# One-hot placing of the value rows, early expert weights, stepwise reload, wide logits and a shorter top-2 selection in a four-layer attention and feed-forward kernel

### What is the reference?

```python
# outer attentions (first and last layer): 16 heads of 16 features over 77 context rows
q = (layernorm(x) @ Wq + bq); k = ctx @ Wk + bk; v = ctx @ Wv + bv
x = x + softmax(mask(q @ k.T * scale)) @ v @ Wo + bo        # by head
...
# second layer's feed-forward: 8 experts, the two most probable of each token
p = softmax(layernorm(x) @ router_w.T)
x = x + sum over the top 2 experts e: p[e] * (gelu(layernorm(x) @ w1[e].T) @ w2[e].T)
...
# third layer: transformer block on the context, then experts that each choose 1024 tokens
p = softmax(layernorm(x) @ wg)
```

### Which lines change?

Five things change. In the outer attentions the values are formed once per batch as rows (77 x 256), and a one-hot matmul with a periodic identity places them in the 10 pieces, both batches at a time. In both routers the logits are formed with the experts on the output partitions, 512 tokens at a time, copied by ScalarE and transposed back. The selection of two experts is two rounds of a maximum over 8 in place of all 64 comparisons. Placing values are made in quarters beside the lanes. The first two tiles' weights are loaded and the first rows are gathered within the dispatch block, and x comes back in eight transfers that the transformer block waits for by pairs. One addition on GpSimd in the transformer block moves ahead of a wait.

```diff
 top2_experts / dispatch_to_tiles
+            sp.wait_ge(experts_ready, 1)
+            for j in range(2):
+                load_weights(sp, j)
             sp.wait_ge(rows_stored, 64)
...
+            pool.wait_ge(rows_stored, 64)
+            pool.wait_ge(index_ready, 1)
+            gather_rows(0)
...
-            sp.wait_ge(experts_ready, 1)
-            for j in range(TILES):
-                e = sp.value_load(experts[0:1, j:j + 1], min_val=0, max_val=E - 1)
...
+            for j in range(2, TILES):
+                load_weights(sp, j)
             for n in range(2):
                 sp.wait_ge(added[n], 32 * len(range(n, TILES, 2)))
-            sp.dma_start(k.x[:], total[0:T, :].rearrange("(t p) d -> p t d", p=P)).then_inc(restored, 16)
-            sp.wait_ge(restored, 16)
+            for m in range(BT // DUO):
+                for b in range(B):
+                    ts = slice(b * BT + m * DUO, b * BT + (m + 1) * DUO)
+                    sp.dma_start(k.x[:, ts, :], total[0:T, :].rearrange("(t p) d -> p t d", p=P)[:, ts, :]
+                                 ).then_inc(k.x_back[m], 16)
...
             def first_moments(n):
+                dve.wait_ge(k.x_back[n - 1], 16 * B)
...
 both routers, TensorE
-            for g in range(NG):
-                if g + 1 < NG:
-                    turn(g + 1)
+            def by_expert(g):
                 pe.wait_ge(hT_ready, g + 1)
...
+                for kc in range(KC):
+                    ins = nc.tensor.matmul(ps[0:E, 5 + g % 2, :], rw[:, kc, :], hT[:, g % 2, kc, :],
+                                           start=(kc == 0), stop=(kc == KC - 1))
+                ins.then_inc(expert_psum, 1)
+
+            def by_token(g):
+                pe.wait_ge(expert_rows, g + 1)
                 for u in range(G):
                     t = g * G + u
-                    for kc in range(KC):
-                        ins = nc.tensor.matmul(ps_l[:, t * E:(t + 1) * E], hT[:, g % 2, kc, u * P:(u + 1) * P],
-                                               rw[:, kc, :], start=(kc == 0), stop=(kc == KC - 1))
-            ins.then_inc(logits_psum, 1)
+                    ins = nc.tensor.transpose(ps_l[:, t * E:(t + 1) * E], of_expert[:, g % 2, u * P:(u + 1) * P],
+                                              k.ident[0:E, 0:E])
+                ins.then_inc(logits_psum, 1)
...
 selection, VectorE
-            chain(nc.vector.tensor_tensor(view(same), other, mine, ALU.is_equal))
-            chain(nc.vector.tensor_tensor(view(more), other, mine, ALU.is_gt))
...
+            best(probs, sel)
+            chain(nc.vector.scalar_tensor_tensor(out=others[:], in0=sel[:], scalar=-4.0, in1=probs[:],
+                                                 op0=ALU.mult, op1=ALU.add))
+            chain.wait()
+            best(others, second)
...
 places, VectorE
             for q in range(PARTS):
-                ms = slice(q * part, (q + 1) * part)
+                ms, ts = slice(q * part, (q + 1) * part), slice(q * part % NT, q * part % NT + part)
+                chain(nc.vector.tensor_tensor(value[:, ms, 1, :], spread(places[:], 1, vs), spread(hi[:, ms], 2, vs),
+                                              ALU.is_equal))
                 nc.vector.tensor_tensor(lane[:, ms, :], spread(lanes[:], 1, [P, part, P]), spread(lo[:, ms], 2, [P, part, P]),
                                         ALU.is_equal).then_inc(lane_ready, 1)
...
 narrow_attention
-            def values(b, lo, hi):
-                pe.wait_ge(context_ready, KC)
-                for f in range(lo, hi):
+            def values():
+                for b in range(B):
+                    for kc in range(KC):
+                        ins = nc.tensor.matmul(ps[0:KEYS, V_BANK, b * D:(b + 1) * D], k.ctxT[:, kc, b * KEYS:(b + 1) * KEYS],
+                                               wv[:, kc, :], start=(kc == 0), stop=(kc == KC - 1))
+                ins.then_inc(v_psum, 1)
+
+            def values_in_place(half):
+                pe.wait_ge(periods_ready, 1)
+                pe.wait_ge(v_rows_ready, 1)
+                for f in range(half * HALF, (half + 1) * HALF):
                     rows, (h0, _) = rows_of(f), heads_of(f)
                     at, wide = f * P % KEYS, min(3, H - h0) * hd
-                    for kc in range(KC):
-                        ins = nc.tensor.matmul(ps[0:rows, VB_BANK[b], f * 3 * hd:f * 3 * hd + wide],
-                                               context[:, kc, b, at:at + rows], wv[:, kc, h0 * hd:h0 * hd + wide],
-                                               start=(kc == 0), stop=(kc == KC - 1))
+                    ins = nc.tensor.matmul(placed(half)[0:rows, f % HALF, :, 0:wide],
+                                           periods[:].rearrange("n r m -> n (r m)")[:, at:at + rows],
+                                           v_rows[:, :, h0 * hd:h0 * hd + wide], start=True, stop=True)
                 ins.then_inc(vb_psum, 1)
...
             constants(pe)
             keys()
-            values(0, 0, HALF)
+            values()
             turn_rows(0)
-            values(0, HALF, FC)
+            values_in_place(0)
             queries(0)
-            values(1, 0, HALF)
+            values_in_place(1)
             turn_rows(1)
-            values(1, HALF, FC)
```

More of the change, by code:

```diff
@@ L1121, in top2_experts, with load_weights, gather_rows @@
         w1_in, w2_in = sb("w1_in", [P, 2, KC, HID]), sb("w2_in", [P, 2, HC, D])
+        hg = sb("hg", [P, 3, 2, D])
         experts_ready, index_ready = sem("experts_ready"), sem("index_ready")
         rows_stored = sem("rows_stored")
+        w1_loaded = [sem(f"w1_loaded{n}") for n in range(2)]
+        w2_loaded = [sem(f"w2_loaded{n}") for n in range(2)]
+        gathered = [sem(f"gathered{n}") for n in range(3)]
+        def load_weights(sp, j):
+            e = sp.value_load(experts[0:1, j:j + 1], min_val=0, max_val=E - 1)
+            if j >= 2:
+                sp.wait_ge(w1_hi_ready, j - 1)
+                sp.wait_ge(w1_lo_ready, j - 1)
+            sp.dma_start(w1_in[:, j % 2], i["L1_ffn_w1T"][bass.ds(e, 1)].rearrange("o (c p) j -> p (o c) j", p=P)
+                         ).then_inc(w1_loaded[j % 2], 16)
+            if j >= 2:
+                sp.wait_ge(w2_hi_ready, j - 1)
+                sp.wait_ge(w2_lo_ready, j - 1)
+            sp.dma_start(w2_in[:, j % 2], i["L1_ffn_w2T"][bass.ds(e, 1)].rearrange("o (c p) j -> p (o c) j", p=P)
+                         ).then_inc(w2_loaded[j % 2], 16)
+        def gather_rows(j):
+            for u in range(2):
+                nc.gpsimd.indirect_dma_start(
+                    out=hg[:, j % 3, u, :], out_offset=None, in_=rows,
+                    in_offset=bass.IndirectOffsetOnAxis(ap=index[:, 2 * j + u:2 * j + u + 1], axis=0)
+                ).then_inc(gathered[j % 3], 16)
         with ExitStack() as early:
             dispatch_to_tiles(nc, k, i, early, sem, ps, rows, total, experts, index, slot_gate,
-                              experts_ready, index_ready, rows_stored)
+                              experts_ready, index_ready, rows_stored, load_weights, gather_rows)
         w1_hi, w1_lo = sb("w1_hi", [P, 2, KC, HID], F32R), sb("w1_lo", [P, 2, KC, HID], F32R)
         w2_hi, w2_lo = sb("w2_hi", [P, 2, HC, D], F32R), sb("w2_lo", [P, 2, HC, D], F32R)
-        hg = sb("hg", [P, 3, 2, D])
         hT_hi, hT_lo = sb("hT_hi", [P, 2, KC, TILE], F32R), sb("hT_lo", [P, 2, KC, TILE], F32R)
@@ L1182, in gather @@
                     pool.wait_ge(hT_psum, j - 2)
[L1183 to L1187, removed]
+                gather_rows(j)
             def add(j):
@@ L1197, in add @@
                     ).then_inc(added[j % 2], 16)
[L1199 to L1202, removed]
+            gather(1)
+            gather(2)
             for j in range(TILES):
@@ L1358, in dispatch_to_tiles @@
     before_b = sb("before_b", [P, P], BF16)
-    more, same = sb("more", [P, NT, E * E]), sb("same", [P, NT, E * E])
-    rank, sel, picked = sb("rank", [P, NT * E]), sb("sel", [P, NT, E]), sb("picked", [P, (NT + 1) * E], BF16)
+    equal, others, second = sb("equal", [P, NT, E]), sb("others", [P, NT, E]), sb("second", [P, NT, E])
+    earlier = sb("earlier", [P, E])
+    sel, picked = sb("sel", [P, NT, E]), sb("picked", [P, (NT + 1) * E], BF16)
     lanes, places, tiles_i = sb("lanes", [P, P]), sb("places", [P, SLOTS]), sb("tiles_i", [P, TILES])
@@ L1438, in _ @@
             turn(0)
+            turn(1)
             pe.wait_ge(loaded, 48)
-            for g in range(NG):
-                if g + 1 < NG:
-                    turn(g + 1)
+            def by_expert(g):
                 pe.wait_ge(hT_ready, g + 1)
+                if g >= 2:
+                    pe.wait_ge(expert_rows, g - 1)
+                for kc in range(KC):
[4 more added lines that the diff above has]
+                pe.wait_ge(expert_rows, g + 1)
                 for u in range(G):
                     t = g * G + u
-                    for kc in range(KC):
```

(125 more changed lines are left out.)

63 lines of the change are left out of this document (30 added, 33 removed).

### What does the profiler show before the change?

One profiled execution on the slowest core, in us unless ns is written; L12 is line 12 of the kernel. 1 busy time (PEld: TensorE's weight loads), 2 busy tenths in 40 slices (PEclk: granted clock), 3 DMA queues, 4 the chain that ended last, 5 costly groups with the idle time before them and its releaser, 6 DMA issues. The chain is left out here.

```text
span 1747.8 us, 25282 instructions
## 1 busy us (share of the span) xinstructions
PE 1461.9 (84%) x9442; PEld 1234.9 (71%) x9442; DVE 1106.4 (63%) x2427; ACT 747.3 (43%) x1285; POOL 641.1 (37%) x436
## 2 busy tenths in 40 slices
PE   7998859998868999994798997656999999599854
PEld 5786658887658999994577775425887888568722
DVE  6675767886546767772656454475676675467578
ACT  2454534443116667661435433102334443044465
POOL 1452125566013556542122222104556555235200
PEclk9898889999869999997799998677999999699978
DMA  5000000000345777754100000404444433500001
GB/s 182 1 1 5 1 1 1 1 1 1 111 149 181 216 216 228 221 160 82 59 1 1 1 1 1 134 4 155 85 98 93 99 85 49 114 1 1 1 0 49
DMA packets 94064, 122.02 MB, mean 70 GB/s; under 512 B 12188, under 2 KB 79159, under 8 KB 93943
## 3 DMA queue, kind: packets, MB, share of 16 engines
q1 hardware_dynamic: 72823, 91.56, 16.3%
q0 software_dynamic: 21120, 28.85, 9.1%
HBM read 94.95 MB, written 25.43 MB: 69 GB/s over the span
## 5 line engine op out<-in xcount | busy, mean ns | idle before, releaser
L2480 POOL DMA_INDIRECT ch_total<-ch_y,ch_index x64 | 107.4, 1678 | 123.8 <-DVE ch_y L2663 108.8
L1194 POOL DMA_INDIRECT t_total<-t_y,t_index x46 | 100.0, 2175 | 138.6 <-DVE t_y L1315 128.6
L3466 POOL TENSOR_TENSOR L_s<-L_s,L_mx 128x1232 f32<-128x1232 f32 x32 | 76.5, 2389 | 141.9 <-DVE L_mx L3545 141.9
L736 PE MATMUL t_ps<-t_hT_hi,t_w_hi 128*128 128x256 f32 x368 | 106.8, 290 | 7.6 <-DVE t_w_lo L1303 6.0
L736 PE MATMUL ch_ps<-ch_hT_hi,ch_w_hi 128*128 128x512 f32 x256 | 104.7, 409 | 9.7 <-DVE ch_hid L2689 6.3
L2600 ACT ACTIVATE ch_silu<-ch_ps 128x512 f32<-128x512 f32 x64 | 38.3, 599 | 172.8 <-PE ch_ps L738 170.7
L736 PE MATMUL t_ps<-t_w_hi,t_act_hi 128*128 128x256 f32 x368 | 105.8, 288 | 0.0
L737 PE MATMUL t_ps<-t_hT_lo,t_w_hi 128*128 128x256 f32 x368 | 105.6, 287 | 0.0
L738 PE MATMUL t_ps<-t_hT_hi,t_w_lo 128*128 128x256 f32 x368 | 105.6, 287 | 0.0
L738 PE MATMUL t_ps<-t_w_hi,t_act_lo 128*128 128x256 f32 x368 | 104.1, 283 | 0.0
L737 PE MATMUL t_ps<-t_w_lo,t_act_hi 128*128 128x256 f32 x368 | 104.1, 283 | 0.0
(11 more groups left out here) (518 smaller groups left out, 4447.6 us busy)
## 6 DMA issues: line engine op xcount, KB each, us to landing
t_w_in<-in_L_ffn_w1T SPq DMA_DIRECT2D x23, 1024.0 KB, 4.9
t_w_in<-in_L_ffn_w2T SPq DMA_DIRECT2D x23, 1024.0 KB, 5.6
ch_w_in<-in_L_ffn_w SPq DMA_DIRECT2D x24, 512.0 KB, 3.7
x<-in_x SPq DMA_DIRECT2D x4, 512.0 KB, 5.0
t_total<-x SPq DMA_DIRECT2D x1, 2048.0 KB
t_rows<-t2d_h SPq DMA_DIRECT2D x1, 2048.0 KB
x<-t_total SPq DMA_DIRECT2D x1, 2048.0 KB, 8.1
tb_w<-in_L_xattn_w SPq DMA_DIRECT2D x2, 1024.0 KB, 9.7
```

What stands on the lines that cost most here:

```text
L736: nc.tensor.matmul(out, sh, mh, start=start, stop=False)
L1194: nc.gpsimd.indirect_dma_start(out=total, out_offset=bass.IndirectOffsetOnAxis(ap=index[:, 2 * j + u:2 * j + u + 1], axis=0), in_=y[:, j % ...
L2480: nc.gpsimd.indirect_dma_start(out=total, out_offset=at(s, u), in_=y[:, s % 2, u, :], in_offset=None, compute_op=ALU.add).then_inc(added[s ...
L3466: nc.gpsimd.tensor_tensor(s[:, n % G], s[:, n % G], spread(mx[:, n % G, :], 2, [P, H, KEYS]), ALU.subtract).then_inc(shifted, 1)
```

### How fast was the old version?

| What | Value |
|---|---|
| time, median of 3 runs | 1747.47 us (1746.74 to 1753.26) |
| the profiled execution's own time | 1749.65 us |
| its span in the profile | 1747.8 us |
| TensorE busy (matmuls) | 1461.9 us, 84% |
| VectorE busy | 1106.4 us, 63% |
| ScalarE busy | 747.3 us, 43% |
| GpSimd busy | 641.1 us, 37% |
| mean granted TensorE clock | 0.908 |

### What was expected?

It took five places where one engine waits on a chain, not the long loops, as the bound. Dispatch 8 + reload 5 + second attention 6 + first attention 4 - choice router 1 = 22 us, so 1725.5 us; predicted 1726, range 1715 to 1739.

### Faster or slower?

Change in run time: -1.5%.

The changed kernel takes 1722.92 us (median of 6 runs, 1716.09 to 1724.97) against 1749.01 us (6 runs, 1746.74 to 1753.26): ratio 0.9845, 95% interval 0.9825 to 0.9865. The profiled execution took 1716.09 us (span 1714.3 us), so it is the shortest of the six; the kernel before was profiled in an execution of 1749.65 us (span 1747.8 us). The two spans differ by 33.5 us, the medians by 26.1 us.

What follows compares the result with a forecast made beforehand.

Steps and rivals of the forecast that it cites:

- five places: Top-2 dispatch 8 us, reload of x 5, second attention 6, first attention 4, choice router minus 1: chains an engine waits on.
- The stretches with the same code: Long loops and other unedited code: no gain counted; each saved wait should simply move everything behind it.
- The second attention's wait of 6.05 us: VectorE's wait for the last value matmuls before the scores: nearly all should go, 6 us.
- The first attention: Same value-matmul code as the second attention, but it waits for its inputs too: 4 us less.
- The first transfers of the reload: VectorE's 15.89 us before the transformer block: two small transfers first instead of 2 MB, a third off, 5 us.
- Early weights and an early gather: Before the first expert matmul: ScalarE's two casts no longer wait for a load, about 5 us less.
- The selection: Top-2 dispatch: VectorE free about 2.5 us sooner, but 28 fillers limit TensorE's gain to 1.21 us idle.
- Quartered values: Before the 64 slot matmuls: no more than the 2.55 us idle, because 44 fillers stand ahead.
- The wide logits: Top-2 and choice routers: eight 512-column products and one more ScalarE hop, plus 1 us in each.
- The moved GpSimd addition: Transformer block: the prediction's sum has no term for it, so it was put at nothing.
- The rival: Emptier prologues lower TensorE's granted clock; three stages losing some 10 us each, about 1755 us; slower given 0.03.

### Why was the prediction right?

The prediction summed the waits that the change takes from TensorE, VectorE and ScalarE at five places, 22 us, and gave 1725.5 us (1726 us as the likeliest); measured were 1722.92 us, 26.1 us less than before. The main cause is that: chains on which an engine waited got shorter, and what stands behind them moved forward. Of the 33.5 us between the two profiled executions, 30.5 us lie in the edited stretches, and in a second profile of the changed kernel these gave 30.0 us. The engine that waits less is VectorE (idle 641.4 us before, 603.3 us after); TensorE is busy for less time (1461.9 us before, 1425.6 us after), with fewer value matmuls and a higher granted clock (0.908 before, 0.924 after). The largest part is the placing of the values in the two outer attentions: scores start 6.12 and 6.09 us sooner, and with the placing as the only change the same two stretches shortened by 6.14 and 6.04 us and the kernel's ratio was 0.9966 (0.9950 to 0.9982).

That the sum came so near is in part luck. Its terms missed in both directions, and the edited stretches gave 8.5 us more than it, most of that through TensorE's clock in the slot matmuls and the choice router, of which it counted nothing as a gain. The stretches with the same code, which it put at nothing, then gave 3.0 us more in one profile of the changed kernel and took back 7.9 us in the other, and timed again on one chip the change saved less: 1727.35 us against 1745.81 us, ratio 0.9885 (0.9860 to 0.9910).

Step by step:

- The second attention's wait of 6.05 us for the last value matmuls should go: it went, 6.09 us. The first attention was put at 4 us, because it also waits for its inputs. Its scores came 6.12 us sooner: TensorE's first matmul waits for inputs until 9.24 us in both kernels, ahead of all that got shorter. But 2.08 us were lost again at once (below), and the next query matmuls started 4.04 us sooner (34.78 against 38.82 us).
- The first transfers of the reload should take a third off the 15.89 us of idle time, 5 us: 4.06 us. What stays ahead of the block is the last two additions to memory, which GpSimd issues one after the other until 4.4 us after the last output (787.51 against 783.12 us), and their landing; then the end of the expert block. The first two transfers had landed at 793.26 us, but SyncE issued all eight in that block (789.84 to 793.80 us) and GpSimd, whose last addition was issued by 787.51 us, came to the block's end only at 793.55 us, so VectorE passed the block's end and started only at 794.95 us.
- Early weights and an early gather should bring 5 us: 3.78 us. The casts no longer wait for a load, as forecast: before, the second stood 3.00 us for its weights. What the term left out is that both casts and the second tile's gather still stand behind the dispatch block's end. In the changed kernel the index was written at 486.34 us and the first cast started at 492.28 us, on weights that had been requested at 470.96 us: the block's end had come to wait for GpSimd's issue of the first gather. TensorE's last wait is for the second tile's rows, 3.46 us until 496.80 us; the casts' chain was done only some 0.4 us before the first expert matmul at 497.57 us, so earlier casts alone would have gained nothing there. The casts, ScalarE's timeline of the kernel before and of the kernel after:

```profile
510.67 1.90 ACT L1272 CAST t_w_hi<-t_w_in 128x2048 fp32r<-128x2048 f32 x1 [40.53 <-DMA t_w_in<-in_L_ffn_w1T]
515.57 1.90 ACT L1276 CAST t_w_hi<-t_w_in 128x2048 fp32r<-128x2048 f32 x1 [3.00 <-DMA t_w_in<-in_L_ffn_w2T]
```

```profile
492.28 1.90 ACT L1278 CAST t_w_hi<-t_w_in 128x2048 fp32r<-128x2048 f32 x1 [30.64 <-PEq L1390]
```

- The selection should gain 1.21 us at most, since 28 fillers stand in TensorE's stream. With narrow logits in front of it that was nearly right: 1.5 us in the two kernels that had the narrow logits and the short selection. In the whole change it gained 2.56 us, because the fillers took 5.99 us after the wide logits (granted clock 1.00) and 7.55 us after the narrow ones of the kernel before (0.82).
- Quartered values should gain the 2.55 us that TensorE idled. They gained 6.32 us. The mis-sized term left out the clock of the matmuls behind the gap: there the 64 slot matmuls took 12.49 us at a granted clock of 0.57. With the selection and the quartered values as the only changes the gap was gone, they ran at 1.00, and the slots came 6.3 us sooner after the order. Over nine profiles they ran at the lower clock in three of four behind the gap and in none of five without it. That the gap alone decides is not shown: with the placing alone they took 7.38 us at 1.00 behind it. With 14 more fillers over the gap and nothing else changed they took 7.28 us at 1.00, though the kernel as a whole was not shown to be faster (ratio 1.0006, 0.9984 to 1.0028).
- The wide logits should cost 1 us in each router. In the top-2 router they cost 1.98 us. In the choice router the sign was wrong: that stretch got 2.69 us shorter, because in the kernel before its last narrow matmuls had run at the lower clock (0.50; the wide ones at 1.00). TensorE's timeline there, before and then after:

```profile
1118.48 1.85 PE L2261 MATMUL ch_ps<-ct_rw,ct_hT 128*128 128x8 f32 x16
1120.18 1.87 PE L2246 MATMUL ch_ps<-ident,ct_h 128*128 128x128 f32 x8
1121.85 6.83 PE L2261 MATMUL ch_ps<-ct_rw,ct_hT 128*128 128x8 f32 x32
```

```profile
1097.39 1.88 PE L2319 MATMUL ch_ps<-ct_hT,ct_rw 128*8 128x512 f32 x4
1099.20 0.41 PE L2327 MATMUL ch_ps<-ident,ct_of_expert 8*128 8x8 f32 x4
```

  As a whole the wide logits are the one part that does not pay: as the only change they made the kernel slower (ratio 1.0045, 1.0018 to 1.0071), and beside it the changed kernel took 1727.35 us with them and 1719.02 us without. Why it is 8 us, where their own stretches show about nothing in sum, stays open; in the profiles the time lies in long loops with the same code.
- The moved GpSimd addition was put at nothing: that stretch of the transformer block got 0.82 us shorter.
- The rival, that the emptier prologues let TensorE's clock fall, was seen in small. In the first attention after the change TensorE idled 3.40 us before the first scores, and the next eight query matmul records took 5.78 us (granted clock 0.63) where the kernel before took 3.70 us. It did not turn the sign: the kernel before had such a stretch too, in the tile loop behind (20 matmul records in 4.48 us against 2.42 us).

What stays open beside that: the parts timed alone (placing 0.34%, selection and quartered values 0.21%, early loads and reload 0.28% less) come to 0.83% in sum, while the three together without the wide logits gave 1.48% (1.25 to 1.71). By the ratios the gap of 0.65 points is little over what the four intervals allow together (the root of the sum of their squares is 0.47); by the medians the parts come to 1.19% and the three together to 1.53%, a gap of 0.35 points, so that there is a gap at all is not sure. In the profiles each part saves its full stretch, and unedited stretches at the lower clock take some of it back.

### What carries over to other kernels?

Sum the idle times that end on the changed chain, and then ask which other engine's stream, such as a run of fillers with a fixed count or a block's barrier, ends the wait once that chain is shorter. Count an idle gap ahead of a run of matmuls twice: for itself, and for what it may do to the granted clock of the matmuls behind it. Work moved into a block to start earlier also holds that block's end: here the dispatch block ended 5.6 us after VectorE's last step (486.56 to 492.16 us) where it had taken 0.3 us (503.94 to 504.28 us).

### What did the runs show of the hardware?

The granted clock of a stretch is not fixed by the stretch's own code. The same 64 slot matmuls behind the same 2.55 us of idle time took 12.49 us in the kernel before and 7.38 us in the kernel with the placing alone, and the same narrow matmuls of the top-2 router reached the logits after 16.3 us in four profiles and after 22.2 us in two. The Trainium skill says in "TensorE: Matmul & The Clock Gate", part 1, that one kernel's count of matmuls at the lower clock varies from run to run. The rows of this case agree: the two profiles of the changed kernel differ by 4.3 us in the first attention's loop and by 5.2 us in the last one's (where the granted clock was 0.88 and 0.86), while in the dispatch, from its statistics to the slots, they agree within 0.05 us.

Single executions of one kernel spread by as much as 19 us here (1733.09 to 1751.81 us over 30 runs of the kernel before), and they sort by the mean granted clock: nine executions at 0.913 or more took 1733.09 to 1743.33 us, the other 21, at 0.912 or less, 1743.97 to 1751.81 us. So a single profile's span is no measure of a change of 10 us. A stretch cut at its own instructions is a better one where its clock holds still: the last attention's statistics to scores took 25.4 to 26.6 us in five profiles without the placing and 19.3 to 20.0 us in four with it.
